# Attention with relative positions beside a mixture of experts: units written out straight, and the fourth low part on VectorE

**Trace summary.** One profiled execution on the slowest core, in us unless ns is written; L12 is line 12 of the kernel. 1 busy time (PEld: TensorE's weight loads), 2 busy tenths in 40 slices (PEclk: granted clock), 3 DMA queues, 4 the chain that ended last, 5 costly groups with the idle time before them and its releaser, 6 DMA issues. The chain is left out here.

```text
span 3746.3 us, 178177 instructions
## 1 busy us (share of the span) xinstructions
PE 3338.8 (89%) x65430; PEld 2632.1 (70%) x65430; DVE 2544.2 (68%) x7245; ACT 2632.0 (70%) x5852; POOL 2740.3 (73%) x3015
## 2 busy tenths in 40 slices
PE   7599999999999999999899989999999999799990
PEld 5367777777777777777777777777777777469990
DVE  7477777676767677777777767676777775634443
ACT  3288778787878787878787878787878886324440
POOL 0198888888888888888888888888888986620006
PEclk9789999999999999999999999999999999569995
DMA  6766666566666565666566666666666663822224
GB/s 215 227 210 206 201 192 208 192 201 198 200 200 200 192 207 192 208 195 206 193 207 200 204 196 200 195 205 193 206 197 203 210 204 126 298 93 64 64 63 140
DMA packets 356582, 703.29 MB, mean 188 GB/s; under 512 B 59545, under 2 KB 168706, under 8 KB 355346
## 3 DMA queue, kind: packets, MB, share of 16 engines
q1 hardware_dynamic: 349458, 673.92, 55.7%
q0 software_dynamic: 6144, 16.79, 1.4%
HBM read 343.02 MB, written 347.46 MB: 184 GB/s over the span
## 5 line engine op out<-in xcount | busy, mean ns | idle before, releaser
L850 POOL TENSOR_TENSOR pt_near<-pt_full,pt_near 128x512 f16<-128x512 f32 (+3 forms) x2176 | 1992.3, 946 | 394.7 <-DVE pt_near L1154 393.9
L1061 ACT ACTIVATE pt_full<-pb,exp_bias 128x512 f32<-128x512 f32 x2048 | 1319.3, 692 | 591.1 <-PE pb L945 544.7
L1134 DVE TENSOR_REDUCE part_max<-pb 128x1 f32<-128x512 f32 (+3 forms) x1376 | 770.7, 574 | 289.6 <-PE pb L903 284.0
L1130 DVE CUSTOM_DVE_ANT_0 near_sum<-pb,skewed 128x512 bf16<-128x512 f32 (+3 forms) x1216 | 675.3, 571 | 344.1 <-PE pb L903 320.1
L997 PE MATMUL pb<-pt_near,table_high 128*128 128x64 f16 (+6 forms) x18432 | 839.2, 188 | 0.8 <-DVE rel_out L1177 0.8
L997 PE MATMUL pb<-pt_near,table_low 128*128 128x64 f16 (+6 forms) x9216 | 823.8, 188 | 0.0
L997 PEld LDWEIGHTS pb<-pt_near,table_high 128*128 128x128 f16 x18432 | 796.0, 97 | 1.0 <-DVE rel_out L1177 0.9
L997 PEld LDWEIGHTS pb<-pt_near,table_low 128*128 128x128 f16 x9216 | 776.6, 97 | 0.0
L937 PE MATMUL pb<-ident,skewed 128*128 128x128 f32 x3840 | 656.2, 290 | 115.9 <-issue 63.5
L1154 DVE CAST pt_near<-pt_full 128x512 f16<-128x512 f32 (+3 forms) x1280 | 617.9, 531 | 5.4 <-ACT pt_full L1061 5.4
L971 PEld LDWEIGHTS pb<-v_head,pt_near 128*128 128x128 f16 x13440 | 434.0, 96 | 202.2 <-issue 130.4
(11 more groups left out here) (182 smaller groups left out, 3970.8 us busy)
## 6 DMA issues: line engine op xcount, KB each, us to landing
skewed<-rel_scratch SPq DMA_DIRECT2D x256, 576.0 KB, 5.3
rel_scratch<-rel SPq DMA_DIRECT2D x416, 319.5 KB, 3.1
rel_scratch<-rel SPq DMA_DIRECT2D x320, 320.0 KB, 2.6
skewed<-rel_scratch SPq DMA_DIRECT2D x64, 512.0 KB, 5.1
skewed<-rel_scratch SPq DMA_DIRECT2D x64, 448.0 KB, 4.4
k_stack<-planes_scratch SPq DMA_DIRECT2D x192, 96.0 KB, 4.7
planes_scratch<-planes SPq DMA_DIRECT2D x64, 256.0 KB, 2.3
rel_scratch<-rel SPq DMA_DIRECT2D x64, 256.0 KB, 2.7
```

What stands on the lines that cost most here:

```text
L850: ins = nc.gpsimd.tensor_tensor(pt_piece(c, 1, a, z, near), pt_full[e][:, (a - 4 * g) * P:(z - 4 * g) * P], pt_piece(c, 0, a, z, near), AL ...
L1061: nc.scalar.activation(pt_full[e][:, :], x_ps[e % 2][:, :], ACT.Exp, bias=exp_bias[:, 0:1]).then_inc(s_exp, 1)
L1130: ins = nc.vector.tensor_tensor_reduce(out=near_sum[:, col:col + z - a], in0=src, in1=skewed[k % 4][:, col:col + z - a], scale=1.0, scalar ...
L1134: ins = nc.vector.tensor_reduce(best, src, axis=AX.X, op=ALU.max)
```

**Timings so far.**

| what | before |
|---|---|
| median of 3 runs | 3741.25 us (3727.88 to 3745.18) |
| profiled execution, its span | 3748.0 us, 3746.3 us |
| TensorE matmul busy | 3338.8 us, 89% |
| VectorE busy | 2544.2 us, 68% |
| ScalarE busy | 2632.0 us, 70% |
| GpSimd busy | 2740.3 us, 73% |
| TensorE clock granted over the span | 0.937 of full speed |
| instructions | 178177 |
| instruction queues q8 and q14 | 9.11 MB and 3.47 MB |

**Computes.**

```python
xn = _layernorm(x)                                   # x: (2, 2048, 256)
# attention
rel_pos = jnp.arange(L)[None, :] - jnp.arange(L)[:, None] + (MAX_LEN - 1)
rel_k, rel_v = relative_k[rel_pos], relative_v[rel_pos]
scores = jnp.einsum('bhld,bhrd->bhlr', Q, K) * scale
scores = scores + jnp.einsum('bhld,lrd->bhlr', Q, rel_k)
attn = softmax(scores)
out = jnp.einsum('bhlr,bhrd->bhld', attn, V) + jnp.einsum('bhlr,lrd->bhld', attn, rel_v)
# mixture of experts
g = einsum('nd,edf->nef', xf, gate_w) + gate_b
u = einsum('nd,edf->nef', xf, up_w) + up_b
y = einsum('ne,ned->nd', probs, einsum('nef,efd->ned', silu(g) * u, down_w) + down_b)
return x + out @ Wo.T + bo + y
```

**Modification.** All units of `attend` are written out straight, with constant semaphore targets, on all engines. The low part of each unit's fourth group (e = 3) is made by VectorE in place of GpSimd, one step later than the other three are asked of GpSimd: between VectorE's first two bank searches of that step and its first two float16 copies. A semaphore of its own (`s_lv`) tells TensorE and ScalarE that it is done.

```diff
--- before.py
+++ after.py
@@ -146,10 +146,8 @@
 
 
 BANKS = 4
-BANK_ITEMS = [item for k in range(PEEL + 2 * STEP + LAG_O) for item in bank_items(k)]
+BANK_ITEMS = [item for k in range(UNITS + LAG_O + HALF_C) for item in bank_items(k)]
 ITEM_INDEX = {item: i for i, item in enumerate(BANK_ITEMS)}
-
-assert (ITEM_INDEX[("rel", PEEL + STEP, 0)] - ITEM_INDEX[("rel", PEEL, 0)]) % BANKS == 0
 
 
 def kind_of(c, blk):
@@ -611,6 +609,7 @@
         s_hd = sem("b_high_vector")
         s_ha = sem("b_high_scalar")
         s_lo = sem("b_low")
+        s_lv = sem("b_low_vector")
         s_zero = sem("b_slots_cleared")
         s_pre = sem("b_stack_rows_set")
         s_kset = sem("b_max_rows_set")
@@ -632,17 +631,12 @@
 
         def pipeline(eng, step):
 
-            for k in range(PEEL):
+            for k in range(UNITS + LAG_O + HALF_C):
                 step(0, k)
-            with eng.Fori(0, UNITS // STEP - 2) as it:
-                for k in range(PEEL, PEEL + STEP):
-                    step(it, k)
-            for k in range(PEEL, 2 * STEP + LAG_O + HALF_C):
-                step(UNITS // STEP - 2, k)
 
         def exists(it, k):
 
-            return k >= 0 and (not isinstance(it, int) or STEP * it + k < UNITS)
+            return 0 <= k < UNITS
 
         def half_at(k, lag):
 
@@ -731,6 +725,13 @@
             else:
                 rows = pt_far[:, part, :]
             return rows[:, (a - 4 * g) * P:(z - 4 * g) * P]
+
+        def wait_low(eng, it, u, e):
+
+            if e < E - 1:
+                eng.wait_ge(s_lo, it * (3 * STEP) + 3 * u + e + 1)
+            else:
+                eng.wait_ge(s_lv, it * STEP + u + 1)
 
         def wait_pt_free(eng, it, u, e):
 
@@ -855,7 +856,7 @@
             def step(it, k):
                 u = k - LAG_X
                 if exists(it, u):
-                    for e in range(E):
+                    for e in range(E - 1):
                         low_part(it, u, e)
                 if V0 <= k % NB < V0 + len(V_STAGES) // 2 and exists(it, (k // NB + 1) * NB):
 
@@ -953,7 +954,7 @@
 
                 c, head, g = u % NB, u // NB, GROUP_ORDER[e]
                 i = c % HALF_C
-                pe.wait_ge(s_lo, it * (4 * STEP) + 4 * u + e + 1)
+                wait_low(pe, it, u, e)
                 if e == 0 and c == 0:
 
                     pe.wait_ge(s_vp, 2 + it * (2 * len(V_STAGES)) + (head + 1) * len(V_STAGES))
@@ -983,7 +984,8 @@
                     if j == 0:
 
                         u = h * HALF_C + HALF_C - 1
-                        pe.wait_ge(s_lo, it * (4 * STEP) + 4 * u + 4)
+                        wait_low(pe, it, u, E - 2)
+                        wait_low(pe, it, u, E - 1)
                 a = 2 * j + quarter // 2
                 ds = range(M_LO, M_HI + 1)
                 order = (0, 1, -1, -2, 2, -3, -4, -5, -6)
@@ -1057,7 +1059,7 @@
                 act.wait_ge(s_x[e % 2], it * (2 * STEP) + 2 * u + e // 2 + 1)
                 if u >= 1:
 
-                    act.wait_ge(s_lo, it * (4 * STEP) + 4 * (u - 1) + e + 1)
+                    wait_low(act, it, u - 1, e)
                 nc.scalar.activation(pt_full[e][:, :], x_ps[e % 2][:, :], ACT.Exp, bias=exp_bias[:, 0:1]).then_inc(s_exp, 1)
 
             def high_part(it, u, e):
@@ -1154,6 +1156,16 @@
                     ins = nc.vector.tensor_copy(pt_piece(c, 0, a, z, near), pt_full[e][:, (a - 4 * g) * P:(z - 4 * g) * P])
                 ins.then_inc(s_hd, 1)
 
+            def low_part(it, u, e):
+
+                c, g = u % NB, GROUP_ORDER[e]
+                dve.wait_ge(s_ha, it * (2 * STEP) + 2 * u + e % 2 + 1)
+                for a, z, near in pieces(c, g):
+                    ins = nc.vector.tensor_tensor(
+                        pt_piece(c, 1, a, z, near), pt_full[e][:, (a - 4 * g) * P:(z - 4 * g) * P],
+                        pt_piece(c, 0, a, z, near), ALU.subtract)
+                ins.then_inc(s_lv, 1)
+
             def read_out(it, h):
 
                 dve.wait_ge(s_pv, it * (4 * STEP) + 4 * HALF_C * (h + 1))
@@ -1215,6 +1227,8 @@
                 if adding:
                     search_bank(it, a, 0)
                     search_bank(it, a, 2)
+                if exists(it, k - LAG_PV):
+                    low_part(it, k - LAG_PV, E - 1)
                 if turning:
                     high_part(it, t, 0)
                     high_part(it, t, 1)
```

**After the run.** The kernel now needs 4.0% less time.

The changed kernel takes 3589.47 us (median of 4 runs, 3583.48 to 3593.85) against 3741.32 us before: a ratio of 0.9599, 95% interval 0.9571 to 0.9627, or 152 us less.

What follows compares the result with a forecast made beforehand. The prediction took TensorE to set the pace in the attention stage, seldom idle. From 3741 us it took 115 us for straight code and 10 us for the moved low part, about 3616 us, range 3570 to 3670 us.

Steps and rivals of the forecast that it cites:

- The looped units' pace against the straight ones': Attention loop: 5.86 us a unit looped against 5.55 us straight, 139 us over 448 units, counted as about 115 us.
- The jump: TensorE's "issue" waits at the loop's 14 turns and exit: 15, 4.2 us each, 63.5 us in all, the sure part.
- Semaphore targets worked out in registers as part of the rest: Looped units: with the refill behind each turn, the rest of straight code's gain beyond 63.5 us; no size of its own.
- The moved low part: Each unit: 1.19 us off GpSimd, about 0.68 us onto VectorE; some TensorE waits go, copies start later, 10 us gained.
- The way to the other side: VectorE's subtraction beside GpSimd's takes twice its time, delaying TensorE 0.35 us a unit: near 3795 us; slower by over 0.5%: 0.06.

**Why the prediction was right in its sum and wrong in one term.**

The prediction was 3616 us and a range of 3570 to 3670; measured were 3589 us. The main cause of the gain is the loop's jumps: with straight code alone the kernel took 3647.0 us beside 3754.2, 104 us by the ratio, and step by step 90 us of that lie in the steps of the loop's 13 jumps. The move of the fourth low part added the rest, 3705.4 us beside 3754.2 when made alone, 44 us by the ratio.

**The looped units' pace against the straight ones': right, the size in part by luck.** The prediction compared 5.86 us a unit in the loop with 5.55 us in the steps already written out behind it, which makes 139 us, and counted 115 us since the sample was short. Straight code alone gave 104 us by the ratio, 107 by the medians, at 5.63 us a unit. The trace of the kernel before held its own experiment, but the sample of two and a half heads was 0.08 us a unit too fast, a third too much in the gain; how far to cut it was a guess, and a good one.

**The jump: right in kind, wrong in count.** It read 15 waits of TensorE for "issue" (time in which it waited for nothing that the profile shows), 4.2 us on average, as 14 turns and the exit. They are 13 waits at jumps, 4.8 us on average, and two of 0.7 and 0.2 us elsewhere; the exit has none. A loop body of 64 steps in place of 32 bears the count out: six turns, five such waits. The wait is also not all: one jump shows 4.43 us of standing and then 8 us at half the clock, and by the step times a jump costs 7.3 us. With 8 jumps fewer, by the body of 64 steps, the kernel took 3703.0 us beside 3743.6, 5.1 us a jump.

**Semaphore targets worked out in registers as part of the rest: small in the step times, not isolated.** Jumps account for 66 us by the timed runs, and for 86 to 95 by the traces, of the 104 to 107. In the step times the looped steps without a jump gained 7 us in all from straight code; no run changed the targets alone.

**The moved low part: the step that failed.** The prediction saw 56 us of TensorE's waits for low parts, said that only some would go, set the later float16 copies against them, and counted 10 us. Measured were 44 us by the ratio, 49 by the medians: 46 of the 56 us of waits went. The copies do wait behind a 0.74 us subtraction, but little of it reached TensorE: GpSimd waited more for VectorE (728 us in place of 355, from 200 to 2880 us) and VectorE less for scores (309 us in place of 550). The 56 us were not spread over the units. They lay in three steps of each head's 16, at the end of and just behind the four in which GpSimd makes four low parts and two pieces of the next head's values, 6.0 us of work where a plain step of TensorE's takes 5.1 to 5.5. With the part moved only in the six units near that work the kernel took 3574.2 us, 73 us less than with straight code alone; moved only in the other ten it took 3664.7 us, 18 us more; and with the value work itself cut and nothing moved it took 3558.8 us (beside 3743.6 for the kernel before) and the waits were gone. So the prediction was right that the move also costs something, in those ten units; what costs there stays open.

**The way to the other side: did not happen.** A subtraction of twice its time, with its delay on TensorE in each unit, would have made about 3795 us. It took 0.74 us against 0.68 estimated, and new waits of TensorE on VectorE's searches are 8 us in 2680.

The sum came within 27 us because the straight code's term was right to a tenth and the move's was small beside it, though a fifth to a quarter of its true size. The two misses also had opposite signs: 8 to 11 us too much for straight code, 34 to 39 us too little for the move.

**What to carry to other kernels.**

Where a loop is peeled, its own trace shows what straight code would do: compare the pace of the peeled steps with that of the looped ones, over whole cycles of the pattern, and look for the engine that stands for "issue" once a turn and for the clock behind it. A wait that adds up to little over a whole run may belong to a few steps in a cycle; find those steps before pricing what removes it, since an engine that is busy 73% of the span can be the late one in a few steps of sixteen. Then move work only there: the same move made in every unit was slower here than in six of sixteen (ratio 0.9599 against 0.9537).

**What the runs showed of the hardware.**

A jump of a loop that all engines take costs more than the standing: TensorE's granted clock was 1.00 before it and 0.50 for the 8 us after TensorE had stood 4.43 us. The 13 waits at jumps were 4.8 us on average, and the steps with a jump and behind it 7.3 us longer than the same steps without one.

With jumps more is fetched than is run: the instruction queues moved 69 to 71 bytes for each instruction of the profile in the two kernels with 13 jumps, 66 with five (a loop body of 64 steps) and 64 with none.

VectorE's instructions are slowed by GpSimd's. With straight code and all low parts on GpSimd, VectorE's copies of 128x512 from float32 to float16 took 594 ns on average, from 300 to 2880 us: 410 of the 686 took 0.4 to 0.5 us, and 55 took 1.2 to 1.4 us. Each of those 55 began while GpSimd made a low part and ended 0.28 us after it was done, with GpSimd at its next instruction by then. All but one lie in steps 9 and 10 of a head, where GpSimd has value work. With the value work cut out, GpSimd's busy share was the same 75% and no copy took 1.2 us, so it is the moment that counts and not the share. GpSimd's own subtractions of that size hardly changed: 1177 ns on average with straight code alone, 1170 with the value work cut, 1183 with the fourth part on VectorE. The copies by shape, with straight code alone and then without the value work:

```profile
L1153 DVE CAST pt_near<-pt_full 128x512 f16<-128x512 f32 x686 | 384.4, 594 | 0.0
```

```profile
L1154 DVE CAST pt_near<-pt_full 128x512 f16<-128x512 f32 x710 | 328.9, 497 | 0.0
```

VectorE's subtraction into `pt_far` took 782 ns where it was moved only near the value work, and 683 ns where it was moved only elsewhere. The two groups by shape, 300 to 2880 us, near and then elsewhere:

```profile
L1172 DVE TENSOR_TENSOR pt_far<-pt_full,pt_far 128x512 f16<-128x512 f32 x178 | 139.1, 782 | 0.0
```

```profile
L1172 DVE TENSOR_TENSOR pt_far<-pt_full,pt_far 128x512 f16<-128x512 f32 x114 | 77.9, 683 | 0.0
```

The Trainium skill (SBUF — State Buffer, section Who interferes with whom) says that a VectorE instruction with two inputs in SBUF contends with a GpSimd instruction that reads SBUF. The 782 against 683 ns agree with that in direction; what the two contend for was not measured here.
